# Contexts fetched during the queries, and two layers written as one or two blocks each, in a twelve-part perceiver on one core

## The edit

It has three parts. **Contexts:** the tiles for context keys, rows, mask and `Wk` move into a class `ContextInput`, allocated before the queries; the first loads (keys of two or three sequences, rows of two) are issued in SyncE's list of the query block, in L2 right behind the other weights and before the norm. `context_columns` loads only what follows. **Retention:** `twice_normed` makes both norms, the second from the statistics of the first, in one block; all the rest is one block in which each engine has one list. Silu is `(tanh(x/2) + 1) x` with the factors of one half moved into tables, the gain and the copies; the scores come out transposed, with a transposed decay table, and go into the output products as they are; the masks go to ScalarE, the cosine products, the gate's gain and one sum to GpSimd, the squares to ScalarE. **Last experts:** routing and experts are one block; all logits share a bank, the comparisons of four tiles are merged where they can be, VectorE adds the bias, ScalarE takes the maximum and the weight, GpSimd adds to `x`.

```diff
+            @block.sync
+            def _(sp):
+                source.issue()
...
+class ContextInput:
...
+    def issue(self):
+        if self.kind == "mask":
+            self.nc.sync.dma_start(self.hidden8[:, :, :], self.A["mask_rows"]).then_inc(self.first_in, 16)
+        if self.kind == "rms":
+            self.nc.sync.dma_start(self.wk[:, :], self.W["Wk"]).then_inc(self.first_in, 16)
+        for s in range(self.KEYS):
+            self.load_keys(s)
+            if s < 2:
+                self.load_rows(s)
...
-                for s in range(BATCH):
+                for s in range(2, BATCH):
                     if s >= KEYS:
                         if dca:
                             sp.wait_ge(S["projected"], NT * (s - KEYS + 1))
                         else:
                             sp.wait_ge(S["scored"], SPAN * (s - KEYS + 1))
-                    sp.dma_start(ctxT[:, s % KEYS, :], A["ctx_T"][s][:, 0:main]).then_inc(keys_in[s % KEYS], 16)
+                        source.load_keys(s)
                     if not dca:
-                        if s >= 2:
-                            sp.wait_ge(S["valued"], SPAN * (s - 1))
-                        sp.dma_start(rows[:, s % 2, :, :], A["ctx_rows"][s]).then_inc(rows_in[s % 2], 16)
+                        sp.wait_ge(S["valued"], SPAN * (s - 1))
+                        source.load_rows(s)
...
+        source = ContextInput(nc, A, ctx, semaphores, kind, W)
...
+            head_queries(nc, M, A, W["Wq"], W["WkT"], kv_heads, source)
         wv = ctx.enter_context(nc.sbuf_tensor(unique("wv_sb"), [P, kv_heads * HD], F32))
         wo = ctx.enter_context(nc.sbuf_tensor(unique("wo_sb"), [P, HEADS, DIM], F32))
         with fetch(nc, (wv[:, :], W["Wv"]), (wo[:, :, :], W["Wo"].rearrange("(h p) m -> p h m", p=P))) as fetched:
-            context_columns(nc, M, A, kind, HD ** -0.5, W)
+            context_columns(nc, M, A, kind, HD ** -0.5, W, source)
+            source.clear()
+            release_later(semaphores)
             heads_out(nc, M, wv, wo, kv_heads, fetched)
...
+def twice_normed(nc, M, gain, fetched_gains, xr, xrT):
...
+                refine(nc, step, first, aid[:, 0, :], aid[:, 1, :])
+                step(nc.vector.tensor_tensor(aid[:, 2, :], first, first, ALU.mult))
+                step(nc.vector.tensor_tensor(aid[:, 2, :], aid[:, 2, :], mv[:, :, 1], ALU.mult))
+                nc.vector.tensor_scalar(aid[:, 2, :], aid[:, 2, :], 1e-5, None, ALU.add).then_inc(S["var"], 1)
+                for t in range(TILES):
+                    last = nc.vector.tensor_scalar(M.XN[:, t, :], M.X[:, t, :], mv[:, t, 0:1], first[:, t:t + 1],
+                                                   ALU.subtract, ALU.mult)
+                step(last)
+                fetched_gains(dve)
+                dve.wait_ge(S["root"], 2)
+                step(nc.vector.reciprocal(second, second))
+                refine(nc, step, second, aid[:, 2, :], aid[:, 1, :])
+                for t in range(TILES):
+                    nc.vector.scalar_tensor_tensor(xr[:, t, :], M.XN[:, t, :], second[:, t:t + 1], gain,
+                                                   ALU.mult, ALU.mult).then_inc(S["ready"], 1)
...
+                for dst, src in ((rot[:, :], A["c_rot32"]), (cs[:, :, :], A["c_half_cs32"]), (own[:, :], A["c_block32"]),
+                                 (decay[:, :, :], A["c_decay_T"])):
+                    sp.dma_start(dst, src).then_inc(S["tables_in"], 16)
+                for dst, src in ((wo[:, :, :], chunked(W["Wo"])), (wg[:, :, :], chunked(W["W_gate"])),
+                                 (wd[:, 0:2, :], W["W_down"][0:2 * P, :].rearrange("(k p) f -> p k f", p=P)),
+                                 (wd[0:INTER - 2 * P, 2, :], W["W_down"][2 * P:INTER, :])):
+                    sp.dma_start(dst, src).then_inc(S["late_in"], 16)
...
+                        t, g = units[u]
+                        pe.wait_ge(S["masked"], 4 * g + 4)
+                        if u >= 2:
+                            pe.wait_ge(S["weighed"], u - 1)
+                        nc.tensor.matmul(bank[u % 2][:, :], conved[:, 2 + g, t * P:(t + 1) * P],
+                                         qh[:, 4 * g:4 * g + 4, t * P:(t + 1) * P], start=True, stop=True).then_inc(S["scored"], 1)
+                    if u >= 1:
+                        t, g = units[u - 1]
+                        if u == 1:
+                            pe.wait_ge(S["gated"], 2)
+                            pe.wait_ge(S["v_kept"], 2)
+                        pe.wait_ge(S["weighed"], u)
+                        for j in range(4):
+                            col = (4 * g + j) * DK
+                            last = nc.tensor.matmul(bank[4 + t // 2][:, (t % 2) * DIM + col:(t % 2) * DIM + col + DK],
+                                                    weighed[:, (u - 1) % 3, j, :], V[:, t, col:col + DK], start=True, stop=True)
+                        last.then_inc(S["o_ready"], 1)
...
+                gate_and_up(0)
+                gate_and_up(1)
+                gate_and_up(2)
+                turn_act(0)
+                gate_and_up(3)
+                turn_act(1)
+                down(0)
+                turn_act(2)
+                down(1)
+                turn_act(3)
+                down(2)
+                down(3)
...
+                bent(4)
+                bent(5)
+                act.wait_ge(S["tables_in"], 64)
+                for h in range(H):
+                    act.wait_ge(S["roped"], h // 4 + 1)
+                    nc.scalar.activation(qh[:, h, :], conved[:, h // 4, :], ACT.Copy,
+                                         scale=own[:, h % 4:h % 4 + 1]).then_inc(S["masked"], 1)
...
+                pool.wait_ge(S["tables_in"], 64)
+                for n in range(4):
+                    pool.wait_ge(S["activated"], n + 1)
+                    nc.gpsimd.tensor_tensor(cosined[:, n, :], conved[:, n, :], cs[:, 0, :], ALU.mult).then_inc(S["cosined"], 1)
...
+                def activate(n):
+                    dve.wait_ge(S["tanh_ready"], n + 1)
+                    nc.vector.scalar_tensor_tensor(conved[:, n, :], tanh[:, n % 3, :], 1.0, conved[:, n, :],
+                                                   ALU.add, ALU.mult).then_inc(S["activated"], 1)
+
+                def rope_one(n):
+                    dve.wait_ge(S["rotated"], n + 1)
+                    dve.wait_ge(S["tables_in"], 64)
+                    nc.vector.tensor_tensor(sined[:, n % 2, :], bank[6 + n % 2], cs[:, 1, :], ALU.mult).then_inc(S["sined"], 1)
+                    dve.wait_ge(S["sined"], n + 1)
+                    dve.wait_ge(S["cosined"], n + 1)
+                    nc.vector.tensor_tensor(conved[:, n, :], cosined[:, n, :], sined[:, n % 2, :], ALU.add).then_inc(S["roped"], 1)
...
+                convolve(0)
+                convolve(1)
+                activate(0)
+                convolve(2)
+                activate(1)
+                convolve(3)
+                activate(2)
+                convolve(4)
+                activate(3)
+                rope_one(0)
+                convolve(5)
+                activate(4)
+                rope_one(1)
+                activate(5)
+                rope_one(2)
+                rope_one(3)
+                for b in range(2):
+                    dve.wait_ge(S["gate_tanh"], b + 1)
+                    nc.vector.scalar_tensor_tensor(gate[:, 2 * b:2 * b + 2, :].rearrange("p t d -> p (t d)"), square[:, b, :], 1.0,
+                                                   bank[4 + b], ALU.add, ALU.mult).then_inc(S["gated"], 1)
+                for u, (t, g) in enumerate(units):
+                    dve.wait_ge(S["scored"], u + 1)
+                    if u >= 3:
+                        dve.wait_ge(S["o_ready"], u - 2)
+                    nc.vector.tensor_tensor(weighed[:, u % 3, :, :], bank[u % 2].rearrange("p (j q) -> p j q", j=4),
+                                            decay[:, 4 * g:4 * g + 4, :], ALU.mult).then_inc(S["weighed"], 1)
...
+        source = ContextInput(nc, A, ctx, semaphores, "dca", W)
...
             late = ctx.enter_context(fetch(nc, (wo[:, :, :], chunked(W["Wo"])), spread_row(nc, row[:, :], W["bo"], DIM)))
+            source.issue()
             layernorm(nc, M)
...
+                fetched(pe)
+                for n, (t, e) in enumerate(PAIRS):
+                    if n >= 7:
+                        pe.wait_ge(S["biased"], n - 6)
+                    for k in range(KD):
+                        last = nc.tensor.matmul(M.bank[n % 7][:, :], M.XNT[:, k, t * P:(t + 1) * P],
+                                                w[:, k, e * DIM:(e + 2) * DIM], start=k == 0, stop=k == KD - 1)
+                    last.then_inc(S["product"], 1)
...
+                fetched(dve)
+                for n, (t, e) in enumerate(PAIRS):
+                    dve.wait_ge(S["product"], n + 1)
+                    if n >= RING:
+                        dve.wait_ge(S["weighed"], n - RING + 1)
```

(35 more changed lines are left out.)

466 lines of the change are left out of this document (353 added, 113 removed).

## The program it belongs to

```python
x = x + _L0_xattn_ref(_layernorm(x), ctx_1024, ...)   # 16 heads of 128, query and key normalised
x = x + _L0_attn_ref(_layernorm(x), ...); x = x + _L0_ffn_ref(_layernorm(x), ...)
x = x + _L1_xattn_ref(_layernorm(x), ctx_1024, mask, ...)
...
x = x + _L2_xattn_ref(_layernorm(x), ctx_1024, ...)   # 16 heads of 16, the last 16 rows apart
x = x + _L2_attn_ref(_layernorm(x), ...)
x = x + _L2_ffn_ref(_layernorm(x), ...)
x = x + _L3_xattn_ref(_layernorm(x), ctx_1024, mask, ...)
x = x + _L3_attn_ref(_layernorm(x), ...)
x = x + _L3_ffn_ref(_layernorm(x), ...)
```

```python
x = rmsnorm(hidden_states, attn_norm_w)
q, k, v = (short_conv_silu(x @ W, conv) for W, conv in ...)   # 4 taps along the sequence, then silu
q, k = (rope(q, cos, sin), rope(k, cos, sin))
o = chunk_retention(q, k, v, gamma)                           # (q k^T * decay) v for each of 8 heads of 32
o = rmsnorm(o, gnorm_w) * (g * sigmoid(g))                    # g = x @ Wg
h = hidden_states + o @ Wo
y = rmsnorm(h, mlp_norm_w); gate, yv = split(y @ W_gate)
return h + (gate * sigmoid(gate) * yv) @ W_down
```

## Where the time went without the edit

| | |
|---|---|
| time, median of 3 runs | 3653.46 us (3650.73 to 3654.89) |
| the profiled execution | 3651.31 us, its span 3649.6 us |
| granted TensorE clock, mean of the span | 0.917 |
| TensorE, VectorE, ScalarE, GpSimd busy | 83%, 65%, 46%, 31% of the span |
| DMA traffic | 110.58 MB, mean 30 GB/s |

### Profiler output for the unedited kernel

How to read it: one execution, slowest core, us unless ns; L and a number is a source line. 1 busy time by engine, 2 the same in 40 slices (tenths; PEclk the granted TensorE clock), 3 DMA queues, 4 the chain that set the end, 5 groups by cost and what they waited for, 6 DMA issues and landing times. The chain is left out here.

```text
span 3649.6 us, 35780 instructions
## 1 busy us (share of the span) xinstructions
PE 3019.9 (83%) x10841; PEld 1534.1 (42%) x10842; DVE 2369.7 (65%) x3813; ACT 1677.3 (46%) x3342; POOL 1147.3 (31%) x952
## 2 busy tenths in 40 slices
PE   7899999998898979999813378888845789999896
PEld 2344444443566634444501233333324434444563
DVE  4688888887275437777295557777854357776246
ACT  2455555555242226666311156666611146665241
POOL 0023333336000006666260035565710036666000
PEclk9999999999899989999856689999957899999998
DMA  1100000000420020110010100000010121100301
GB/s 61 75 0 19 19 19 19 19 10 0 111 71 1 0 95 28 37 37 10 13 51 8 37 18 10 19 10 1 1 37 6 41 75 37 37 28 1 107 1 41
DMA packets 73488, 110.58 MB, mean 30 GB/s; under 512 B 15792, under 2 KB 61776, under 8 KB 71888
## 3 DMA queue, kind: packets, MB, share of 16 engines
q1 hardware_dynamic: 73296, 108.29, 9.2%
HBM read 107.23 MB, written 1.05 MB: 30 GB/s over the span
## 5 line engine op out<-in xcount | busy, mean ns | idle before, releaser
L766 POOL TENSOR_TENSOR acc<-acc,probs 128x512 f32<-128x512 f32 (+2 forms) x768 | 981.2, 1278 | 797.1 <-ACT probs L585 773.6
L466 PE MATMUL psum<-QT,ctxT 128*128 128x512 f32 (+1 forms) x1248 | 638.2, 597 | 29.2 <-DMA ctxT<-in_ctx_T 26.6
L483 PE MATMUL psum<-probs,ctx_rows 128*128 128x512 f32 (+1 forms) x1248 | 633.4, 594 | 17.0 <-ACT probs L585 7.3
L666 DVE TENSOR_TENSOR probs<-probs,psum 128x512 f32<-128x512 f32 (+2 forms) x832 | 558.4, 675 | 27.6 <-PE psum L507 27.6
L604 ACT COPY probs<-psum 128x512 f32<-128x512 f32 (+2 forms) x624 | 362.9, 582 | 286.1 <-PE psum L466 282.6
L420 PE MATMUL psum<-wk_sb,ctxT 128*128 128x512 f32 (+1 forms) x832 | 391.1, 598 | 28.8 <-DMA ctxT<-in_ctx_T 17.1
L689 DVE SCALAR_TENSOR_TENSOR top<-psum,hidden,top 128x512 f32<-128x512 f32 (+1 forms) x384 | 287.5, 749 | 155.2 <-ACT probs L604 153.1
L763 POOL COPY acc<-probs 128x512 f32<-128x512 f32 x64 | 45.4, 709 | 1056.5 <-ACT probs L585 1056.5
L483 PEld LDWEIGHTS psum<-probs,ctx_rows 128*128 128x128 f32 (+1 forms) x1248 | 234.0, 190 | 319.9 <-issue 278.6
L539 ACT ACTIVATE ksq<-psum 128x1024 f32<-128x1024 f32 (+1 forms) x208 | 212.5, 1022 | 314.5 <-PE psum L420 311.3
L466 PEld LDWEIGHTS psum<-QT,ctxT 128*128 128x128 f32 (+1 forms) x1248 | 218.9, 188 | 253.3 <-issue 207.4
(11 more groups left out here) (423 smaller groups left out, 4064.5 us busy)
## 6 DMA issues: line engine op xcount, KB each, us to landing
ctx_rows<-in_ctx_rows SPq DMA_DIRECT2D x24, 832.0 KB, 4.5
ctxT<-in_ctx_T SPq DMA_DIRECT2D x24, 800.5 KB, 5.4
ctxT<-in_ctx_T SPq DMA_DIRECT2D x8, 792.5 KB, 4.5
wq_sb<-in_L_xattn_Wq SPq DMA_DIRECT2D x3, 2048.0 KB, 7.8
wo_sb<-in_L_xattn_Wo SPq DMA_DIRECT2D x3, 2048.0 KB, 9.9
wd<-in_L_ffn_wd SPq DMA_DIRECT2D x1, 3072.0 KB, 11.5
w_q<-in_L_attn_w_aq SPq DMA_DIRECT2D x8, 256.0 KB, 3.3
w_o<-in_L_attn_w_ao SPq DMA_DIRECT2D x1, 2048.0 KB, 10.1
```

The source lines that it names most:

```text
L466: nc.tensor.matmul(M.bank[i % BANKS][0:m, :], key, M.QT[:, s, HG * (g % U):HG * (g % U + 1), :], start=True, stop=True).then_inc(S["scored ...
L483: last = nc.tensor.matmul(M.bank[V_BANKS[g % len(V_BANKS)]], rows[0:m, s % 2, t, :], probs[0:m, j % RING, :], start=t == 0, stop=t == NT - 1)
L666: nc.vector.tensor_tensor(x, x, M.bank[M_BANKS[g % len(M_BANKS)]][0:m, :], ALU.subtract).then_inc(S["shifted"], 1)
L766: nc.gpsimd.tensor_tensor(a, a, x, ALU.add).then_inc(S["summed"], 1)
```

## Measured

Run time went down by 3.6%.

The changed kernel takes 3523.97 us (median of four, 3520.57 to 3526.67), the kernel before 3654.18 in the same runs: a ratio of 0.9643, 95% interval 0.9632 to 0.9654.

The account below looks back on a forecast made before the run. Bound: TensorE's DMA waits at context stages, the retention's chain of blocks with no engine near full, VectorE in the last experts. Gains 51.5 + 56.6 + 11.1 = 119.2 us off 3651.3 give 3532.1, as a median 3534; range 3516 to 3562.

Parts of the forecast that it names:

- my mixing and SyncE terms: Contexts: early loads delaying queries by 0.5 us each in L0, L1, L3 (1.5), and SyncE's extra issues costing 0.3 in L2.
- The clock term: Contexts: shorter gaps keep TensorE's clock up, 2.5 us each for L1 and L3, 2.0 L0, 0.8 L2; 7.8 in all.
- the prediction's own upper bound of 66: Retention: gain of 66 us if the gains come at the statistics' end and the clock is full throughout.
- the lock: Retention: VectorE steps with two SBUF inputs and GpSimd SBUF reads exclude each other; 5 us, time 3539; rival, chance 0.05.
- the unit of 1.85: Retention, scores and outputs: each of eight units takes 1.85 us with a wait, against 2.22 before.
- the slow clock over two units: Retention, scores and outputs: the first two of eight units run at 1.2 GHz, within 18.9 us for all.
- The clears: Behind the retention: SyncE clears 48 semaphores instead of some 8 before the next layer's loads, costing 1.2 us.
- GpSimd beside VectorE: Retention: 0.07 us for each activation and rotary sum beside GpSimd, under 0.5 in all.
- The rule that I gave 0.05: Retention: whole-instruction exclusion between VectorE with two SBUF inputs and GpSimd reading SBUF; 5 us, time 3539, chance 0.05.
- The slow clock: Rival: shorter waits need not raise the clock; contexts give 43.7, retention 38, experts 11.1, time 3561; chance 0.16.
- The slower loops: Rival: context tiles moved in SBUF slow the four context loops; at 5% 151 us lost, time 3685; chance 0.04.
- The early loads: Rival: the queue mixes context loads with query weights, delaying queries; contexts give 25, time 3561; chance 0.05.

## Afterwards

### Why the prediction was right, and where its sizes were off

**Contexts: right, 51.5 forecast, 51.5 measured, with two errors of one size.** From the first statistics to the first product the four layers gained 14.8, 12.4, 5.6 and 12.6 us (L0, L1, L2, L3), 45.4 in all, where the gaps less my mixing and SyncE terms gave 43.7. The mixing was nothing in L1 and L3 (their queries start 9.6 and 9.2 us after the statistics, before 10.0 and 9.5), 0.85 in L0, where the gain rows, the last and smallest loads, land later. L2's 0.3 for SyncE came out at 0.33. The clock term was 7.8 and the rest of the four layers 6.1: L0 gained 0.9 and not 2.0, L2 1.7 and not 0.8. That the two errors cancel is luck. So is part of L2's 7.3: with the same early loads its layer took 655.2 or 655.3 us in four kernels and 657.2 or 657.3 in four others.

**Retention: right mechanism, 57.8 forecast, 65.9 measured.** That is the prediction's own upper bound of 66, but neither condition of that bound held: VectorE still waited 2.55 us for the gains, and the granted clock was 0.79. Instead every step was sized too long: the norm 13.05 against 12.6, to the scores 33.8 against 31.3, scores and outputs 18.9 against 15.5, to the end 40.4 against 38.6.

- To the scores: I took each convolution at 3.17, a spacing in the old chain, and each activation at 0.79, a duration with a gap. In one instruction stream VectorE starts the next step 0.59 us after the start of an activation that lasts 0.68 (2657.30, 2657.89): neighbours overlap. A convolution takes 2.98 from start to start and a rotary pair 1.3, not 1.46. Six, six and four of them make 1.1 + 1.2 + 0.6 = 2.9 us; the lock takes 0.6 of it back.
- Scores and outputs: the unit of 1.85 was right within 6% (2686.11 - 2684.36 = 1.75). The term that was mis-sized is the slow clock over two units: only the four records of the first two scores were slow (2.92 us), so the first two units cost about 1.5 us beyond their period and not 4.1.
- To the end: up to the gate products 19.5 us for my 20.9, from there on 19.1 for 19.5.
- The gains do end the wait at the second root, 2.55 us, as forecast. The profile names no releaser there (`issue`); the run with the gains a layer ahead shows it.

**The clears: right.** 1.2 forecast, 1.0 measured in this profile; in the other kernels with these clears the layer behind took 41.3 to 43.0 us, so 0 to 1.6. The price that no row of before showed is now 0.053 to 0.064 us each, by the (2.58 - 0.45) us of some 40 added clears and by the run with 48 more.

**GpSimd beside VectorE: the result right, the reason wrong.** I took 0.07 us for each meeting from the earlier trace rows, a mean of 192 maxima. That mean hides the lock, which the trace of before has in this very group: 159 of the 192 maxima took 0.68 to 0.73 us and 33 took 0.83 to 1.35, and each of the 33 ended 0.55 us behind the end of a GpSimd sum that had begun before it. One of them:

```profile
267.87 1.27 POOL L766 TENSOR_TENSOR acc<-acc,probs 128x512 f32<-128x512 f32 x1 [2.68 <-ACT probs L585]
268.56 1.12 DVE L693 TENSOR_TENSOR top<-probs,top 128x512 f32<-128x512 f32 x1
```

The rule that I gave 0.05 is the true mechanism; its price, 5 us by my count, was wrong too, since only one of the ten steps with two SBUF inputs meets a cosine product. The order of the instructions kept it to 0.57. A mean can't show whether a wait is rare and long or frequent and short; the row of a single instruction can.

**Last experts: right.** 11.1 forecast, 13.1 in this profile and 12.2 to 13.6 in those of the kernels above that kept them. TensorE starts 15.2 us after the statistics, where I had 16.4 for the landing; it then takes 30.5 for my 31.0; behind its last product come 3.3 us, not 3.8.

**The rivals.** The slow clock stayed in part: 0.79 in the retention, 0.69 before, and some 4 us of it could still be had. It did not stay in the contexts, where 7.8 us of its price lay; most of the price, 18.6 us, lay in the retention, which came out shorter than forecast all the same. The slower loops did not come: L1 and L3 gained all of their gap. The early loads were early, but for the 0.85 us in L0.

**Two slips of the working.** The lower end of the range, 3516, does not follow from its bounds: 55 + 66 + 13 = 134 off 3653.5 gives 3519.5, and a little less than all of it would put the end higher. The result lies inside either way. And the two pieces of the expert weights are issued 0.5 us apart, so the second lands 2.9 us behind the first and not 2.4; nothing of the sum hangs on it.

The sum: 51.5 + 65.9 + 13.1 - 1.0 + 2.2 (chance, attention of L3) - 1.0 (small differences elsewhere and at the start) = 130.7, the difference of the spans but for rounding.

### What to carry to other kernels

Read the first instruction behind each change of block: where it waits for a DMA that nothing earlier needed to hold back, the wait (7.5 to 17 us here) and the half clock behind it can both be had back by issuing it one block earlier. Merge blocks where halves of the work can overlap across the seam, and size the merged chain by the distance from start to start of neighbouring steps, not by durations taken between waits. Before giving work to GpSimd, list which VectorE steps beside it read two SBUF tiles, and put it beside those that read PSUM.

### What the runs showed of the hardware that I had not expected

- A VectorE step with two SBUF inputs took 1.04 to 1.67 us in place of 0.68 where it met a GpSimd product, and GpSimd's own took 1.5 in place of 1.27 (four in 6.08 us).
- A `tensor_scalar` of only 128x2 from SBUF took 0.39 us beside a GpSimd sum and 0.16 without (in the changed kernel, at 2708.89 and 2707.83). In all ten kernels with this step it ended 0.02 to 0.03 us behind the end of the sum.
- SyncE took 0.064 us for each of 48 added clears of a semaphore, and the next layer's first load came behind all of them.
- Kept at work in its stands by products that nobody reads, TensorE was granted 1.00 over the projections and from the output norm to the end of the retention, and the layer took 91.3 us and not 95.7.
